# The start of an attention and FFN layer: the load of x, the first two heads' weight maxima and the order of the first evictions

**Profiler page.** The page is one execution under the profiler, slowest core; times in us unless marked ns, Lnnn a source line. Parts: engine busy times, 40 slices in busy tenths (PEclk is TensorE's granted clock), DMA queues, the critical chain, the costliest instruction groups (busy, mean ns, idle before and its releaser), DMA issues.

```text
span 2206.9 us, 46722 instructions
## 1 busy us (share of the span) xinstructions
PE 2139.3 (97%) x13120; PEld 1155.8 (52%) x13120; DVE 1821.7 (83%) x4045; ACT 1595.9 (72%) x2293; POOL 1105.4 (50%) x527
## 2 busy tenths in 40 slices
PE   4899999999999999999999999999999999999799
PEld 2455555555555555555555555555555555555365
DVE  5688888888888888988888889888888888888876
ACT  2677777777777777777777777777777777777444
POOL 2655555555555555555555555555555555555200
PEclk9999999999999999999999999999999999999999
DMA  5898887887887778777877777878877878787411
GB/s 122 174 156 159 154 158 149 156 158 157 154 151 152 156 147 157 154 157 148 155 152 154 149 155 155 158 146 156 157 156 151 157 156 159 149 156 154 79 39 38
DMA packets 1172040, 322.89 MB, mean 146 GB/s; under 512 B 1095264, under 2 KB 1171360, under 8 KB 1172000
## 3 DMA queue, kind: packets, MB, share of 16 engines
q1 hardware_dynamic: 1172000, 322.40, 75.3%
HBM read 49.55 MB, written 4.26 MB: 24 GB/s over the span
## 4 chain that ended last, share of the span: by engine, by line
PE 80%; DVE 13%; issue 4%; DMA 1%; SPq 1%; POOL 1%; ACT 0%; DVEq 0%; ACTq 0%; POOLq 0%
PE s_ps L473 25%; PE o_ps L489 25%; PE u_ps L451 13%; PE u_ps L463 7%; DVE mx L1048 5%; PE u_ps L501 3%; PE o_ps L501 3%; PE s_ps L622 3%; DVE acc L1073 1%; PE o_ps L666 1%; PE u_ps L666 1%; DVE cst L928 1%; DVE v L1029 1%; DVE qT L1024 1%; PE u_ps L606 1%
## 5 line engine op out<-in xcount | busy, mean ns | idle before, releaser
L407 POOL TENSOR_TENSOR p_hl<-prob,p_hl 128x1024 f16<-128x1024 f32 x512 | 1091.2, 2131 | 939.8 <-ACT p_hl L713 921.8
L704 ACT ACTIVATE prob<-s_ps,nbias,cst 128x1024 f32<-128x1024 f32 x512 | 616.9, 1205 | 455.1 <-DVE nbias L1050 454.9
L1048 DVE TENSOR_REDUCE mx<-s_ps 128x1 f32<-128x1024 f32 x512 | 625.7, 1222 | 257.7 <-PE s_ps L473 250.4
L473 PE MATMUL s_ps<-kT,qT 128*128 128x512 f16 x3072 | 748.7, 380 | 9.0 <-ACT prob L704 8.9
L489 PE MATMUL o_ps<-pT,v 128*128 128x512 f16 x3072 | 748.8, 380 | 8.4 <-DMA pT<-p_hl 8.4
L713 ACT CAST p_hl<-prob 128x1024 f16<-128x1024 f32 x512 | 535.4, 1046 | 44.1
L489 PEld LDWEIGHTS o_ps<-pT,v 128*128 128x128 f16 x3072 | 300.9, 98 | 373.5 <-issue 14.1
L473 PEld LDWEIGHTS s_ps<-kT,qT 128*128 128x128 f16 x3072 | 295.5, 98 | 316.5 <-ACT prob L704 7.5
L451 PE MATMUL u_ps<-xnT,w_hl 128*128 (+1 forms) x1518 | 370.2, 380 | 7.2 <-DVE kT L1024 4.5
L451 PEld LDWEIGHTS u_ps<-xnT,w_hl 128*128 128x128 f16 x1518 | 147.2, 98 | 189.2 <-issue 7.8
L463 PEld LDWEIGHTS u_ps<-w_hl,xnT 128*128 (+1 forms) x3048 | 180.8, 98 | 30.0
(11 more groups left out here) (106 smaller groups left out, 1568.8 us busy)
## 6 DMA issues: line engine op xcount, KB each, us to landing
w_raw<-w_qkv SPq DMA_DIRECT2D x132, 192.0 KB, 2.7
pT<-p_hl SPq DMA_TRANSPOSE x1024, 3.1
wo_raw<-w_out SPq DMA_DIRECT2D x64, 128.0 KB, 2.7
stage<-rows SPq DMA_DIRECT2D x64, 128.0 KB, 3.6
out<-acc SPq DMA_DIRECT2D x8, 512.0 KB, 2.9
acc<-x SPq DMA_DIRECT2D x1, 2944.0 KB, 13.8
acc<-x SPq DMA_DIRECT2D x1, 1152.0 KB, 8.9
rows<-cst SPq DMA_DIRECT2D x64, 1.0 KB, 3.2
```

Source lines behind the costliest of these rows:

```text
L407: nc.gpsimd.tensor_tensor(p_hl[:, i, LO, :], prob[:, i, :], p_hl[:, i, HI, :], ALU.subtract).then_inc(p_lo, 1)
L473: last = nc.tensor.matmul(s_ps[i % 2][:, half * CH:(half + 1) * CH], qT[:, par, a, c * CH + i * P:c * CH + (i + 1) * P], kT[:, par, b, hal ...
L704: nc.scalar.activation(prob[:, i, :], s_ps[i % 2][:, :], ACT.Exp, bias=nbias[:, c:c + 1], scale=col(EXP_SC + head_par), accum_out=rsum[:, ...
L1048: nc.vector.reduce_max(mx[:, c:c + 1], s_ps[i % 2][:, :], X).then_inc(s_max, 1)
```

**Starting point.**

- median of 3 runs: 2209.7 us (2208.91 to 2209.74)
- the profiled execution: its time, its span: 2208.71 us, 2206.9 us
- busy PE, DVE, ACT, POOL: 97%, 83%, 72%, 50%
- PE in the first two of 40 slices (55 us each): 4 and 8 tenths
- granted clock of PE, mean: 0.997
- chain that ended last, by engine: PE 80%, DVE 13%, issue 4%, the rest about 1% or less each
- the chain from 111.64 us on: score, PV and unit matmuls of PE, 1.29 us a piece, back to back

**Task.**

```python
# x (4, 1024, 256) f32; 16 heads of 128
x = x + attn(layernorm(x), w_qkv, w_out)      # softmax attention, every head with its own k and v
x = x + ffn(layernorm(x), w1, w2, w3)
# ffn: q(w) = clip(round(w / (mean|w| + 1e-8)), -1, 1)
#      bitlinear(sigmoid(bitlinear(x, q(w1))) * bitlinear(x, q(w2)), q(w3))
```

**Modification.** x is asked for on ACT's own queue at the start, in three pieces: tiles 0 to 3, tiles 4 to 8, and the rest once the second has landed. The maxima of heads 0 and 1 go across the partitions on chip: PE transposes the two columns into two rows, DVE reduces each to one value, keeps its exponent and puts it on a 2x2 diagonal, and a matmul with ones spreads it to all partitions. Head 0's stands between the statistics of the tiles; head 1's maximum comes ahead of the low parts of the transposed tiles, and its two DVE parts behind them, and PE does it just ahead of its first unit. On DVE the low part of a unit moves behind the next score tile's row maximum. The third head's weights are split by ACT and DVE in the first body, no longer by POOL in the prologue.

```diff
@@ layout @@
+        ones = stage[0:2, 6144 - 5 * P:6144 - 4 * P]
+        square = [spread[0:2, 4 * par:4 * par + 4] for par in range(2)]
@@ sync @@
             raw_load(0, 0)
             raw_load(1, 1)
-            sp.wait_ge(w_max, 1)
-            values_out(rows_of(0, 4), slice(W_MAX, W_MAX + 4), pair_out)
-            sp.wait_ge(pair_out, 16)
-            values_in(rows_of(0, 4), 4, pair_in)
-            sp.dma_start(acc_t[:, 0:AHEAD, :], x_v[:, 0:AHEAD, :]).then_inc(x_in[0], 16)
             sp.wait_ge(w_split, 1)
             raw_load(0, 2)
             raw_wo(0, 0)
...
-            sp.dma_start(acc_t[:, AHEAD:TILES, :], x_v[:, AHEAD:TILES, :]).then_inc(x_in[1], 16)
@@ gpsimd @@
-            gp.wait_ge(w_scaled, 1)
             for head in range(2):
+                gp.wait_ge(first_scaled, head + 1)
                 for part in range(3):
                     split(head, part, head)
-            low(0, 0, None)
-            gp.wait_ge(w_scaled, 2)
-            gp.wait_ge(v_done, 2)
-            for i in range(1, CT):
-                split(0, i - 1, 2)
+            for i in range(CT):
                 low(i, i, None)
@@ tensor @@
+            def spread_maxima(par):
+
+                pe.wait_ge(first_max, par + 1)
+                nc.tensor.transpose(s_ps[1][0:2, par * P:(par + 1) * P], cst[:, both(W_MAX, par)],
+                                    ident[:, :]).then_inc(first_row, 1)
+                pe.wait_ge(first_diag, par + 1)
+                nc.tensor.matmul(s_ps[1][:, CH + 2 * par:CH + 2 * par + 2], ones[:, :], square[par][:, 2:4],
+                                 start=True, stop=True).then_inc(first_wide, 1)
+
             pe.wait_ge(ident_set, 1)
+            spread_maxima(0)
             for i in range(len(first_banks)):
...
+            spread_maxima(1)
             pe.wait_ge(w_split, 1)
             for u in range(FIRST_ALONE):
@@ scalar @@
+            act.dma_start(acc_t[:, 0:CT, :], x_v[:, 0:CT, :]).then_inc(x_in[0], 16)
+            act.dma_start(acc_t[:, CT:AHEAD, :], x_v[:, CT:AHEAD, :]).then_inc(x_in[1], 16)
+            act.wait_ge(x_in[1], 16)
+            act.dma_start(acc_t[:, AHEAD:TILES, :], x_v[:, AHEAD:TILES, :]).then_inc(x_in[2], 16)
             for i, bank in enumerate(first_banks):
                 turned(i + 1, bank, i // KD, i % KD, AHEAD, 0)
...
             for i in range(CT):
+                if i > 0:
+                    first_high(FIRST_ALONE + i - 1)
                 exponential(0, i, 0, i, early=True)
                 p_high(i, i, None)
-                first_high(FIRST_ALONE + i)
+            first_high(FIRST_ALONE + CT - 1)
...
-                        if r % 2 == 0 and i == 0 and not (first and r == 0) and not last:
-
-                            act.wait_ge(w_scaled, n + 2)
+                        if r % 2 == 0 and i == 0 and not last:
+
+                            act.wait_ge(w_scaled, n + 1)
                             act.wait_ge(v_done, 2 * n + 2)
                             split_high(par)
@@ vector @@
+            nc.vector.memset(ones[:, :], 1.0)
             nc.vector.memset(cst[:, :], 1.0).then_inc(cst_set, 1)
             dve.wait_ge(cst_set, 1)
-            w_maximum(0, 16 * KD, wo=False)
-            w_maximum(1, 16 * KD, wo=False).then_inc(w_max, 1)
-            dve.wait_ge(pair_in, 16)
-            step(across(slice(W_ALL, W_ALL + 4), 4, ALU.max))
-            step(power_of_two(slice(W_ALL, W_ALL + 4), slice(W_EXP, W_EXP + 4)))
-            step(inverse_scale(slice(W_EXP, W_EXP + 4), slice(W_INV, W_INV + 4)))
-            nc.vector.reciprocal(cst[:, W_MUL:W_MUL + 4], cst[:, W_INV:W_INV + 4]).then_inc(w_scaled, 1)
-            for par in range(2):
+            def first_square(par):
+
+                few = square[par]
+                dve.wait_ge(first_row, par + 1)
+                step(nc.vector.reduce_max(few[:, 0:1], s_ps[1][0:2, par * P:(par + 1) * P], X))
+                step(nc.vector.tensor_scalar(few[:, 1:2].bitcast(I32), few[:, 0:1].bitcast(I32), 0x7F800000, None,
+                                             ALU.bitwise_and))
+                nc.vector.tensor_scalar(few[:, 2:4], ident[0:2, 0:2], few[:, 1:2], None, ALU.mult).then_inc(first_diag, 1)
+
+            def first_scales(par):
+                dve.wait_ge(first_wide, par + 1)
+                step(nc.vector.tensor_scalar(cst[:, both(W_INV, par)], s_ps[1][:, CH + 2 * par:CH + 2 * par + 2],
+                                             2.0 ** -60, 1.0 / W_SCALE, ALU.max, ALU.mult))
+                nc.vector.reciprocal(cst[:, both(W_MUL, par)], cst[:, both(W_INV, par)]).then_inc(first_scaled, 1)
                 exponent_scales(par)
-            out_scale(0, 0)
 
             dve.wait_ge(x_in[0], 16)
-            for c in range(AHEAD):
+            for c in range(CT):
+                tile_stats(c, c)
+            w_maximum(0, 16 * KD, wo=False).then_inc(first_max, 1)
+            dve.wait_ge(x_in[1], 16)
+            dve.wait_ge(ident_set, 1)
+            for c in range(CT, CT + 2):
+                tile_stats(c, c)
+            first_square(0)
+            for c in range(CT + 2, AHEAD):
                 last = tile_stats(c, c)
             step(last)
+            first_scales(0)
+            out_scale(0, 0)
             ln_guesses(AHEAD)
             ln_roots(AHEAD)
             for c in range(len(first_banks) // KD):
                 ln_apply(c, AHEAD, 0)
+            w_maximum(1, 16 * KD, wo=False).then_inc(first_max, 1)
             for i, bank in enumerate(first_banks):
                 ln_low(i + 1, bank, i // KD, i % KD, AHEAD, 0)
+            first_square(1)
+            first_scales(1)
...
             for i in range(CT):
                 maximum(0, i, i, 0)
-                w_scale(0, 16, i, 0)
-                first_low(FIRST_ALONE + i)
+                if i > 0:
+                    first_low(FIRST_ALONE + i - 1)
+                if i >= 2:
+                    w_scale(0, 16, 2 * i - 4, 0)
+                    w_scale(0, 16, 2 * i - 3, 0)
+            first_low(FIRST_ALONE + CT - 1)
...
-                        if r % 2 == 0 and i == 1 and not (first and r == 0) and not last:
-                            split_low(par, n)
+                        if r % 2 == 0 and i == 1 and not last:
+                            split_low(par, n + 1)
```

More of the change, by code:

```diff
@@ L148, in layer @@
         u_ps = [pb("u_ps0"), pb("u_ps1")]
-        x_in = [sem("x_in0"), sem("x_in1")]
+        x_in = [sem("x_in0"), sem("x_in1"), sem("x_in2")]
         w1_in, w2_in, w3_in = sem("w1_in"), sem("w2_in"), sem("w3_in")
@@ L154, in layer @@
         cst_set = sem("cst_set")
+        first_max, first_row, first_diag, first_wide = sem("first_max"), sem("first_row"), sem("first_diag"), sem("first_wide")
+        first_scaled = sem("first_scaled")
         w_max = sem("w_max")
-        pair_out, pair_in = sem("pair_out"), sem("pair_in")
         max_out, max_in = [sem("max_out0"), sem("max_out1")], [sem("max_in0"), sem("max_in1")]
@@ L307, in _ @@
             raw_wo(0, 0)
-            sp.wait_ge(w_max, 2)
+            sp.wait_ge(w_max, 1)
             values_out(rows_of(0, 2), both(W_MAX, 0), max_out[0])
@@ L359, in body @@
                             sp.wait_ge(ident_set, 1)
-                            sp.wait_ge(w_max, n + 3)
+                            sp.wait_ge(w_max, n + 2)
                             values_out(rows_of(z, 2), both(W_MAX, z), max_out[z])
@@ L1104, in norm_step @@
                         if first:
-                            dve.wait_ge(x_in[1], 16)
+                            dve.wait_ge(x_in[2], 16)
                         if norms[1]:
```

**Predicted.** PE bounds the kernel by when it starts running almost gap-free. x 4.6 us earlier less 2.5 lost, plus 6 from the exponential rounds, puts PV at about 58 us; of 10 us, 9.5 kept: 2200 us, range 2194.5 to 2205.

**After the run.** The kernel now needs 0.62% less time.

The changed kernel takes 2196.0 us (2192.5 to 2197.0, 5 runs) against 2208.9 (5 runs) for the kernel before; the ratio is 0.9938, 95% interval [0.9926, 0.9951]: 12.9 us or 0.6% faster. The profiled execution took 2192.52 us, span 2190.3 us, so it is one of the fastest, and the span is 16.6 us shorter than that of before. Busy shares are PE 98%, DVE 83%, ACT 73%, POOL 50%; PE's first slice (55 us) rose from 4 to 5 tenths and its second from 8 to 9.

The account below looks back on a forecast made before the run.

Parts of the forecast that it names:

- What bounds the kernel: Whole kernel: PE, busy 97% of the span, sets the end; only how early it runs almost without a gap counts.
- x would come 4.6 us earlier: Kernel start: x asked for at about 1 us beside 768 KB of weights, ninth tile at 12 to 13, about 4.6 earlier.
- The first gain: Kernel start: asking for x at about 1 us instead of 8.59 brings its ninth tile about 4.6 us earlier.
- PE's stop for the second head's diagonal: Ahead of PE's first unit: waiting for DVE's diagonal loses 2.5 us, so the first exponential comes 2.1 us earlier, at 38.7.
- The round of the first exponentials: First exponentials: with the next maximum ahead of the low part, about 5 us a round becomes ACT's 3.1, 6 us less.
- POOL no longer delays the low parts: Before PV: POOL's low parts no longer stand behind the third head's weights; its 2.6 us split goes to ACT and DVE.
- The first PV product at about 58 us: End of the first exponentials: PV, at 68.13 us before, should start at about 58.
- Of 10 us at that product 9.5 are kept: From PV to the end: the chain from 68 to 111 us mostly just shifts, so 9.5 of 10 us are kept.
- The strongest way to the slower side: Early x delays weights, PE's stop costs 5 us, first body misses its weights for another 10: 2214 us; slower, chance 0.03.

**Why the prediction was right, and which of its terms were not.**

The change was forecast to bring 9.7 us (from 2209.7 to 2200 us, range 2194.5 to 2205) and brought 12.9 (2208.9 to 2196.0 us). **The main cause is that the start of the kernel lost two waits: the round trip of the weight maxima through DRAM, which held both the request for x and DVE's statistics of it, and the ring of DVE and ACT in the first four exponentials.** PE's stage without gaps began 18.0 us earlier in one profiled execution of the changed kernel and 12.6 in another, and what is behind it moved with it: over the eight profiled executions of the two kernels and their variants the start of that stage lies between 93.25 and 115.81 us, and the time less that start only between 2097.5 and 2099.6.

The ring's share is shown by a run: with DVE's old order alone put back, the changed kernel lost 6.2 us (2201.8 us). The early request for x brought about 1.8 us of the time (2197.8 us with x asked for behind the weights, the intervals overlapping), and the third head's split off POOL 1.5 (2198.1 us, overlapping too). The remaining 3.4 us of the 12.9 fall to the maxima going by PE. No run put the round trip alone back into the changed kernel, so that figure is a remainder; it fits the traces of the kernel with x behind the weights, where PE's first transpose came 6.4 us earlier than in the old kernel, less 2.5 us for PE's new stop.

The time fell into the range partly by luck. The gain from x was put 4.7 us too small, and matmuls at PE's lower clock were not in the sum; the two errors pull in opposite directions. Two of the five runs, at 2192.5 and 2192.7 us, are below the range.

- *What bounds the kernel: PE reaches its gap-free stage earlier, and the rest is unchanged.* Right. Up to the end of attention the changed kernel's marks stay 18.0 us ahead in the first profile (PE resumes behind its last wait for an exponential at 2037.71 us against 2055.71). Only the last PV products gave 1.4 us back.
- *x would come 4.6 us earlier, its ninth tile at 12 to 13 us.* Mis-sized: PE's first transpose of x came 9.3 us earlier (28.30 to 19.03), as the nine tiles had landed by 7.34, 6.6 us after the first request and with the weights beside them. The step took the old transfer's 8.9 us as the price of 1152 KB and added the weights to it. With x asked for only behind the weights, its last tile came 5.4 us after the request. In the kernel before, the 256 KB broadcast of the maxima had gone along with x and probably slowed it (84% busy DMA engines moved 89 GB/s); no run shows that alone. DVE's steps from there to the transposes did stay as long (10.8 and 10.5 us).
- *The first gain was put down to the early request of x.* That was incomplete. The early request alone, with the maxima still through DRAM, made the old kernel 4.6 us slower (2214.1 against 2209.5 us): the small store of the maxima took 6.3 us instead of 1.4 behind the bulk of x, and the weights 5.9 instead of 2.8. With the maxima by PE and x asked for behind the weights, 6.4 of the 9.3 us were there. The early request is worth the last 2.9 us in the traces, and only with nothing small and urgent behind it on the DMA engines.
- *PE's stop for the second head's diagonal costs 2.5 us.* Right as a wait: from first transpose to first unit 3.9 us became 6.4. But the forecast left out PE's clock. In four of five profiled executions with that stop (the changed kernel twice, three variants of it), the twelve matmuls behind it took 4.4 to 5.3 us instead of 2.8. With the matmul that spreads the diagonal moved behind two units they took 3.1 in the one profile, and that kernel ran in 2192.6 us, an interval that overlaps the changed kernel's.
- *The round of the first exponentials falls from 5 us to ACT's 3.1: 6 us less.* Right. From the first exponential to the last low part 19.2 us became 12.4, and with DVE's order put back alone 5.01 us a round and 6.2 us of the time returned.
- *POOL no longer delays the low parts.* Right in kind, and small: with the split of the third head's weights back on POOL, 2198.1 us, about 1.5 to 2 us more and not clear of noise, though PE waited 4.00 us for a transposed tile there.
- *The first PV product at about 58 us.* It came at 51.6 in one profile and at 57.6 in the other. The second agrees by two errors that cancel, 4.7 us too little for x and about 6 us of slow matmuls not counted.
- *Of 10 us at that product 9.5 are kept.* Right in kind: in the first profile 16.5 us there became 18.0 at the gap-free stage and 16.6 at the end.
- *The strongest way to the slower side, weights delayed by the early x.* It was real, and happened in the old kernel with only its request for x moved (weights landed at 7.6 and 8.8 us against 4.3 and 5.8). In the changed kernel most of it is hidden: DVE makes the statistics of four tiles meanwhile, and then still waits 1.74 us for the weights.

The parts do not add up exactly, as the same kernel, unedited, had profiles 5.4 us apart at the stage without gaps (93.25 and 98.67 us), with equal waits. The old kernel's own profile has such matmuls too (six in 2.74 us from 60.04, behind its last low part), so part of the first profile's 18.0 us is clock. The Trainium skill ("TensorE: Matmul & The Clock Gate", section "What's actually happening") describes a clock of two levels, 1.2 and 2.4 GHz, that follows how busy the array has recently been, and a count of slow matmuls that varies from run to run. The traces agree: six 512-column matmuls take 2.74 us at a granted clock of 0.50 and 1.46 at 1.00. Which single wait drops the clock in which run is open.

**What to carry to other kernels.**

Before asking for bulk data earlier, list what small and urgent transfers will then be behind it; take those off the DMA engines first (here two transposes, two small matmuls and a few DVE steps of 0.14 to 0.27 us replaced a store, a 256 KB broadcast load and its reduction), then move the bulk. In a ring of two in-order engines, put the operation that starts the other engine's next turn ahead of the one that ends its last; that gave 6 us in four rounds for no instruction less. And take two profiles of a kernel whose PE waits early on: two of the same kernel differed by 5.4 us at the stage without gaps.

**What the runs showed of the hardware that was not expected.**

- A 2 KB store that was asked for at 9.77 us, while a load of 2944 KB from another queue was under way, took 6.3 us to land; in the kernel before, with no other transfer under way, it took 1.4.
- PE ran at half rate in a stretch where the granted clock is shown as 1.00. In the second profile of the changed kernel the windows read 1.00 from 26 to 30 us, yet twelve matmuls took 5.30 us from 25.72 and the weight loads stand 0.43 us apart (26.12, 26.55, 26.98):

```profile
26.00:28.00 2.00, 2.00 (x6) 1.00 0.00 0
28.00:30.00 2.00, 2.00 (x7) 1.00 0.04 1
```

  Six matmuls in 2 us is the rate of the stretches that read 0.50 (50 to 52 us of the same profile), and in three other executions the same twelve matmuls took 4.4 to 4.5 us while the column read 0.50 to 0.60. So the column is most likely wrong here; that something else halved the rate is not excluded. The Trainium skill ("TensorE: Matmul & The Clock Gate", section "Seeing it yourself") warns that the trace's clock events on trn2 have been observed to be unreliable; the column and the durations disagree here.
- Steps of nine elements on DVE, 0.17 us elsewhere, took 1.3 and 1.5 us where one began beside an operation of POOL, and ended with it. Timeline of the changed kernel, where POOL's ends are 12.89 + 1.48 = 14.37 and 14.45 + 1.65 = 16.10:

```profile
12.89 1.48 POOL L396 TENSOR_TENSOR w_raw<-w_raw,cst 128x768 f32<-128x768 f32 x1
13.08 1.32 DVE L858 TENSOR_SCALAR ln_y<-ln_y 128x9 int32<-128x9 int32 x1
...
14.45 1.65 POOL L399 TENSOR_TENSOR w_hl<-w_raw,w_hl 128x768 f16<-128x768 f32 x1
14.64 1.49 DVE L875 TENSOR_TENSOR ln_t<-ln_t,ln_a 128x9 f32<-128x9 f32 x1
```

  Before and after have two of them each, so they move no difference there, but about 2.5 us of the way from x to PE are such steps. The old kernel with only its request for x moved had three (1.39, 1.31 and 1.49 us), and lost 1.1 us more on that way. That POOL is the cause rests on the ends that coincide; no run took POOL's work away.
